# One-hots moved ahead of a head's products, a negation moved to ScalarE, and one chunk summed without a fold

## The chip, the cores and the metric

One core of one Trainium2 chip. The metric is device time in microseconds (us) of one execution, the median of the runs shown. TensorE (PE) multiplies matrices, VectorE (DVE) and ScalarE (ACT) work on tiles, GpSimd (POOL) does elementwise work and issues gathers and scatters, SyncE (SP) issues the other transfers. Each engine runs its own queue of instructions in order; semaphores order the engines against each other.

## What is computed

A long convolution with a state of outer products (an "attention" layer), followed by a mixture of experts; 16 x 128 tokens of width 256:

```python
kv = jnp.einsum('bhil,bhjl->bijhl', k_, v_)              # k = v = ctx; 16 heads of 8 dims, 2 batches, 256 positions
y = irfft(rfft(kv, n=2 * L) * rfft(ssm_kernel, n=2 * L))[..., :L]
out = y + kv * D[None, None, None, :, None]
out = jnp.einsum('bijhl,bhil->bjhl', out, q_)            # q = layernorm(x)
x = x + out
...
xf = layernorm(x).reshape(-1, 256)                       # 2048 tokens
scores = softmax(xf @ gate_w.T)                          # 64 experts
gate_vals, idx = top_k(scores, 6)
buf = jnp.full((64, 128), N).at[fe, pos].set(ft)         # each expert's tokens, at most 128
h = silu(xe @ w1) * (xe @ w3); ye = h @ w2               # routed experts
z = silu(xf @ sw1.T) * (xf @ sw3.T) @ sw2.T              # shared expert
x = x + routed + z
```

The kernel reads the leading axis of 16 as tiles of 128 tokens, and the outer products of a head are symmetric, so it keeps 48 of 64 pairs.

## The kernel before

Tokens come as 16 tiles (t) of 128, in 4 groups (g) of 4 tiles. Each group has 16 heads, so the first stage has 64 steps n, with n = 16 g + d. Four steps make a chunk c = n // 4. Each engine has its own loop over n, written out by hand; the order in that loop is the order of its queue.

In a step n, GpSimd makes the pair products of the head (`products`, L352, two instructions, four heads ahead of TensorE at most). TensorE convolves them with a Toeplitz matrix of the taps (`conv`, L940 to L942) into one of three banks. VectorE multiplies the bank by q (`times_q`, L467, three instructions) into `prod`, and so frees the bank for the convolution three heads on (`y_used`). At the end of a chunk the eight slices of `prod` are folded to four by one addition: for the chunks in `FOLD_BY_DVE` by VectorE (`fold`, L594), for chunks 8, 10, 11, 12 and 14 by GpSimd (`half`, L362), which issues it after the pair products of the next chunk's last head and waits for the fourth head's `y_used`. TensorE then adds up the four slices with the identity matrix (`sum_over_i`, L953), in step 4 c + 6, right after that step's convolution; ScalarE copies the sum out (`evac_o`, L777).

Between the heads of group g the engines work on the tokens of group g - 1 and g - 2. VectorE does so in `between(n)`, after the head's products. For group g - 1: d = 3, 4 residual sums (L476) and statistics, d = 6 moments, d = 11 the largest logits (`largest`, L498) and their negation (`negm`, L504), then in steps 12 to 15 the best six (`best`, `choose`) and the slot numbers (`keys_of`). For group g - 2, in steps 0 to 3: `decode` once, and for each tile the expert one-hot (L566, `e_hot`) and the rank one-hot (L575, `rank_hot`); there are two buffers of each, so the rank one-hot of tile t waits for the table of tile t - 2 (`table_done`). ScalarE scales the expert one-hot by the token number (`hot`, L812), in its own steps d < 4, after the copy of a sum. TensorE multiplies the two into the slot table (`table`, L1032) in steps d = 2 to 5, after that step's convolution and sum. In step d = 3 it transposes the summed output (L977), in steps 10 and 11 the normalised rows (L996) and it multiplies by the gate (`logits`, L1008), in step 15 come the ranks. ScalarE's `softmax` (L799) waits for `negm`, since the exponential has it as bias; the token-group of the last four tiles has its softmax in two halves.

After step 63 a tail follows: the last sum, the last group's normalisation, routing and tables, the first four shared-expert halves. Then `slot_token` is ready, and a third stage runs 64 routed experts with the rest of the shared one: GpSimd gathers an expert's rows and scatters its results back, TensorE multiplies. Its first 14 experts' weights are loaded early, the others as the buffers come free.

So the one-hots of tiles 0 to 3 belong to the steps 32 to 35, those of tiles 4 to 7 to the steps 48 to 51. The fold of chunk 8 is released by the products of step 35, that of chunk 11 by step 47, that of chunk 12 by step 51.

Of the kernel before, what the change touches and what calls it, by code (L numbers as in the profile page):

```python
# [8 lines left out]
ALU = mybir.AluOpType  # L9
ACT = mybir.ActivationFunctionType  # L10
# [3 lines left out]
H, HD = 16, 8  # L14
LB = L // P
TOKENS = B * P
GB = 4
# [6 lines left out]
CH = 4  # L24
# [11 lines left out]
XR = BLK  # L36
YE_R = 8
FOLD_BY_DVE = (0, 1, 2, 3, 4, 5, 6, 7, 9, 13)
WA = 2 * 2 * FI
STEP = 4096.0  # L40
BIG = 1.5 * 2.0 ** 35
# [34 lines left out]
def build(nc, x, ctxT, taps, dskip, gateT, wa, wb, sw13, sw2, sw2t, out):  # L76
# [4 lines left out]
    with stack:  # L81
# [44 lines left out]
        top = sb("top", [P, GB, 8])  # L126
        negm = sb("negm", [P, GB])
# [65 lines left out]
        def YE(i):  # L193
# [19 lines left out]
        kv_ready, conv_done, y_used, pool_half, dve_half, osum_done, o_ready, o_tr = [sem(n) for n in (  # L213
            "kv_ready", "conv_done", "y_used", "pool_half", "dve_half", "osum_done", "o_ready", "o_transposed")]
# [4 lines left out]
        xf_tr, xfT_ready, logit_done, top_done, negm_ready, ex_ready, rsum_ready, score_ready = [sem(n) for n in (  # L219
            "xf_transposed", "xfT_ready", "logit_done", "top_done", "negm_ready", "ex_ready", "rsum_ready", "score_ready")]  # L220
# [15 lines left out]
            return sum(sum_of(d) == i for d in range(e))  # L236

        def folds_before(c, by_dve):
            return sum((d in FOLD_BY_DVE) == by_dve for d in range(c))

        def wait_he(eng, n):

# [64 lines left out]
        def _(pool):  # L307
# [73 lines left out]
            for n in range(NH):  # L381
                if n == H:
                    pool.wait_ge(s_c1, 16)
                products(n)
                if n == H + 1:
                    more_constants()
                if n == H + 4:
                    numbers(expert_no, -1, E)
                if n % CH == CH - 1 and n >= 2 * CH - 1 and n // CH - 1 not in FOLD_BY_DVE:
                    half(n // CH - 1)  # L390
                if n in SCALE_AT:
                    scale1(SCALE_AT.index(n) + 1)
                if n % H == 10 and n > H:
                    scale2(n // H - 1, GB * (n // H - 1), GB * (n // H))
# [48 lines left out]
        def _(dve):  # L443
# [12 lines left out]
            def times_q(n):  # L456
                g, h = divmod(n, H)
                c = n // CH
                dve.wait_ge(conv_done, n + 1)
                if n % CH == 0 and c >= 2:  # L460
                    dve.wait_ge(osum_done, c - 1)
                y = Y[n % len(Y)][:, 0:LA * KV].rearrange("p (a c) -> p a c", c=KV)
                first = y[:, :, 0:ALL].rearrange("p a (i j) -> p a i j", j=HD)
                second = y[:, :, ALL:KV].rearrange("p a (i j) -> p a i j", j=HH2)
                for i, j, yij in ((0, slice(0, HD), first), (HH2, slice(HH2, HD), second),
                                  (HH2, slice(0, HH2), first[:, :, :, HH2:HD].rearrange("p a j i -> p a i j"))):
                    last = dve.tensor_tensor(  # L467
                        prod[:, c % 2, i:i + HH2, :, n % CH, j].rearrange("p i a j -> p a i j"), yij,
                        qT[:, g, :, h * HD + i:h * HD + i + HH2].unsqueeze(3).to_broadcast([P, LA, HH2, j.stop - j.start]),
                        ALU.mult)  # L470
                last.then_inc(y_used, 1)
# [20 lines left out]
            def largest(g, pairs=(0, 1)):  # L492
                for pair in pairs:
                    dve.wait_ge(logit_done, 2 * g + pair + 1 if g == GROUPS - 1 else 2 * g + 2)
                    if g:
                        dve.wait_ge(negm_ready, 2 * g - 1)
                    for j in (2 * pair, 2 * pair + 1):
                        last = dve.max(top[:, j, :], logit(g, j))  # L498
                    last.then_inc(top_done, 1)
                for pair in pairs:  # L500
                    dve.wait_ge(top_done, 2 * g + pair + 1)
                    if g:
                        dve.wait_ge(ex_ready, GB * g)
                    dve.tensor_scalar(negm[:, 2 * pair:2 * pair + 2], top[:, 2 * pair:2 * pair + 2, 0], -1.0, None,  # L504
                                      ALU.mult).then_inc(negm_ready, 1)

            def best(g):
                for j in range(GB):
# [40 lines left out]
            def decode(g):  # L549
                dve.wait_ge(keys_done, g + 1)  # L550
                if g:
                    dve.wait_ge(ehot_ready, GB * g)
                    dve.wait_ge(rhot_ready, GB * g)
                dve.tensor_scalar(kbig[:, :, :], keys[:, :, 0:TOPK], BIG, None, ALU.add).then_inc(decoded, 1)
                dve.wait_ge(decoded, 4 * g + 1)
                dve.tensor_scalar(epart[:, :, :], kbig[:, :, :], -BIG, None, ALU.add).then_inc(decoded, 1)
                dve.tensor_scalar(e6[:, :, :], kbig[:, :, :], -BIG, 1.0 / STEP, ALU.add, ALU.mult).then_inc(decoded, 1)
                dve.wait_ge(decoded, 4 * g + 2)
                dve.tensor_tensor(rank6[:, :, :], keys[:, :, 0:TOPK], epart[:, :, :], ALU.subtract).then_inc(decoded, 1)
# [19 lines left out]
            def onehots(t):  # L579
                expert_onehot(t)  # L580
                rank_onehot(t)
# [45 lines left out]
            def between(n):  # L627
                g, d = divmod(n, H)
                if n in STATS_AT:
                    i = STATS_AT.index(n)  # L630
                    if i == 0:
                        dve.wait_ge(s_x1, 16)
                    stats1((GB + 2 * i, GB + 2 * i + 1))
                    if i % 2:
                        variance1(GB + 2 * i - 2, GB + 2 * i + 2)
                if g == 0:
                    return
                t = GB * (g - 1)
                if g >= 2 and d < 4:
                    if d == 0:  # L640
                        decode(g - 2)
                    onehots(t - GB + d)
                if d in (3, 4):
                    x2(t + 2 * (d - 3))
                    x2(t + 2 * (d - 3) + 1)
                if d in (4, 5):
                    stats2(t + 2 * (d - 4))
                    stats2(t + 2 * (d - 4) + 1)
                if d == 6:
                    moments2(GB * g - GB, GB * g)  # L650
                if d == 11:
                    largest(g - 1)
                if d == 12:
                    best(g - 1)
                if d == 13:
                    choose(g - 1)
                if d == 15:
                    keys_of(g - 1)
# [16 lines left out]
            for n in range(NH):  # L675
                if n == 3:
                    add_diagonal(3)
                    dve.wait_ge(s_tready, H // 4)
                if n == 2 * H:
                    dve.wait_ge(s_setup, 9)  # L680
                if n % H == 0:
                    dve.wait_ge(q_ready, 2 * (n // H) + 2)
                times_q(n)
                if n % CH == CH - 1 and n // CH in FOLD_BY_DVE:
                    fold(n // CH)
                if n == NH - 2:
                    fold_last(slice(0, CH - 1), NH - 1)
                if n == NH - 1:
                    fold_last(slice(CH - 1, CH), NH)
                between(n)  # L690
            g, t = GROUPS - 1, B - GB
# [57 lines left out]
        def _(act):  # L749
# [42 lines left out]
                               ACT.Copy).then_inc(xfT_ready, 1)  # L792

            def softmax(g, tiles=range(GB)):
                act.wait_ge(negm_ready, 2 * g + tiles[-1] // 2 + 1)
                if g:
                    act.wait_ge(replaced, g)
                for j in tiles:
                    act.activation(ex[:, j, :], logit(g, j), ACT.Exp, bias=negm[:, j:j + 1], scale=1.0,  # L799
                                   accum_out=exsum[:, j:j + 1]).then_inc(ex_ready, 1)  # L800
# [58 lines left out]
            for n in range(6, NH):  # L859
                g, d = divmod(n, H)  # L860
# [56 lines left out]
        def _(pe):  # L917
# [24 lines left out]
                pe.matmul(y[:, w:2 * w], lhsT=T[:, h, 0:P], rhs=kv1, start=False, stop=True).then_inc(conv_done, 1)  # L942

            def sum_over_i(c):
                if c in FOLD_BY_DVE:
                    pe.wait_ge(dve_half, folds_before(c, True) + 1)
                else:
                    pe.wait_ge(pool_half, folds_before(c, False) + 1)
                if c:
                    pe.wait_ge(o_ready, c)  # L950
                n = HD // 2
                for i in range(n):
                    last = pe.matmul(OS, lhsT=ident[:, :],  # L953
                                     rhs=prod[:, c % 2, i, :, :, :].rearrange("p a h j -> p (a h j)"),
                                     start=i == 0, stop=i == n - 1)
                last.then_inc(osum_done, 1)
# [265 lines left out]
```

## Time and profile before

| | before |
|---|---|
| median of 3 runs | 407.1 us (406.56 to 407.69) |
| profiled execution, its own time | 405.23 us |
| span of the profiled execution, first to last instruction | 403.3 us |
| mean granted TensorE clock (1.00 is full) | 0.967 |
| TensorE busy | 359.4 us, 89% of the span |
| VectorE busy | 203.4 us, 50% |
| ScalarE busy | 132.5 us, 33% |
| GpSimd busy | 278.7 us, 69% |

The shares are means over three different stages: heads up to about 130 us, the tail to about 153 us, and the experts. A timeline row has start, duration, engine, line, operation, what it writes and reads, its shape and how many instructions were merged; in brackets stands the idle time ahead of it and what ended that. The printed duration of several matmuls holds the last one's tail, which the next instruction overlaps.

### The profile page before, as it was taken

The numbers are of one execution on the slowest core, as the hardware profiler recorded it, in microseconds if no ns is written. First come the engines' busy times: TensorE is split into PE (matmuls) and PEld (weight loads), VectorE is DVE, ScalarE is ACT, GpSimd is POOL, SyncE is SP. The second block draws the span as 40 slices with busy tenths as digits, with TensorE's granted clock in tenths as the row PEclk, the third lists the DMA queues.
The fourth block names the chain that finished last, engine by engine and source line by source line (L and its number), as shares of the span: only waits on it lengthen the run. The fifth ranks groups of instructions, "written<-read, shape, count | busy, mean of one in ns | idle before, by whom it ended". The sixth has DMA issues, their size and how long they took to land.

```text
span 403.3 us, 6364 instructions
## 1 busy us (share of the span) xinstructions
PE 359.4 (89%) x1846; PEld 288.1 (71%) x1846; DVE 203.4 (50%) x646; ACT 132.5 (33%) x393; POOL 278.7 (69%) x306
## 2 busy tenths in 40 slices
PE   1999999899899977999999999799989999999940
PEld 1989998899798753677777667577766767777730
DVE  3698989979988881233333232223323232233224
ACT  4424342232233671323333333233323232323210
POOL 8889775688772206577767887788778778886552
PEclk9999999999999995999999999899999999999985
DMA  8999993001001012599999999999999995554768
GB/s 277 387 340 368 299 287 125 2 2 66 2 0 67 0 66 76 128 297 253 265 256 270 217 276 227 241 251 252 259 225 271 237 262 108 95 89 54 173 210 292
DMA packets 45505, 76.35 MB, mean 189 GB/s; under 512 B 4928, under 2 KB 27968, under 8 KB 45344
## 3 DMA queue, kind: packets, MB, share of 16 engines
q1 hardware_dynamic: 33184, 57.07, 44.1%
q0 software_dynamic: 12288, 18.88, 25.5%
q8 instruction: 16, 0.26, 0.3%
q14 instruction: 17, 0.14, 0.1%
HBM read 58.20 MB, written 17.73 MB: 188 GB/s over the span
## 4 chain that ended last, share of the span: by engine, by line
PE 48%; DMA 21%; DVE 11%; issue 8%; POOL 8%; ACT 2%; SPq 1%; POOLq 0%; DVEq 0%; ACTq 0%
PE bank L1053 14%; DMA routed_sum<-prod,slot_token 10%; PE bank L1090 8%; DMA qT<-token_rows,slot_token 8%; POOL routed_sum L416 6%; PE bank L953 5%; PE bank L940 4%; PE bank L942 3%; PE bank L941 3%; DVE prod L467 3%; POOL qT L406 2%; PE bank L1072 2%; DVE rank_hot L575 2%; PE bank L1100 2%; PE bank L1008 2%
## 5 line engine op out<-in xcount | busy, mean ns | idle before, releaser
L416 POOL DMA_INDIRECT routed_sum<-prod,slot_token x64 | 101.5, 1585 | 39.8 <-issue 14.6
L1053 PE MATMUL bank<-w_sb,xn 128*128 128x352 f32 x256 | 89.0, 470 | 1.5 <-DVE he L608 0.8
L406 POOL DMA_INDIRECT qT<-token_rows,slot_token x64 | 67.9, 1060 | 27.0 <-issue 16.8
L608 DVE TENSOR_TENSOR he<-ge,bank 128x176 f32<-128x176 f32 x93 | 31.1, 338 | 106.6 <-ACT ge L827 83.3
L827 ACT ACTIVATE ge<-bank 128x176 f32<-128x176 f32 x93 | 29.5, 317 | 145.5 <-PE bank L1053 145.5
L352 POOL TENSOR_TENSOR kv<-kT 128x256 f32<-128x256 f32 (+1 forms) x128 | 67.6, 559 | 12.5 <-PE bank L942 12.3
L1090 PE MATMUL bank<-wb_sb,kv 96*128 96x256 f32 x256 | 66.4, 381 | 0.0
L1053 PEld LDWEIGHTS bank<-w_sb,xn 128*128 128x128 f32 x256 | 49.4, 194 | 20.1 <-issue 2.6
L467 DVE TENSOR_TENSOR prod<-bank,qT 128x128 f32<-128x128 f32 (+1 forms) x192 | 50.6, 323 | 7.1 <-PE bank L942 6.0
L619 DVE TENSOR_SCALAR prod<-bank,qT 128x256 f32<-128x256 f32 x64 | 31.0, 484 | 43.5 <-PE bank L1090 36.1
L1090 PEld LDWEIGHTS bank<-wb_sb,kv 96*128 96x128 f32 x256 | 43.6, 190 | 3.5
L940 PE MATMUL bank<-kv,T 128*128 128x192 f32 x128 | 32.8, 339 | 9.5 <-DVE T L668 9.0
L1053 PE MATMUL bank<-sw_sb,kT 128*128 128x352 f32 x128 | 40.8, 459 | 0.0
L1100 PEld LDWEIGHTS bank<-ident,qT 128*128 128x128 f32 x128 | 17.5, 143 | 28.7 <-DMA qT<-token_rows,slot_token 14.8
L1072 PE MATMUL bank<-ident,he 128*96 128x128 f32 (+1 forms) x178 | 33.2, 275 | 0.9 <-issue 0.9
L1100 PE MATMUL bank<-ident,qT 128*128 128x128 f32 x128 | 25.4, 281 | 8.9 <-DMA qT<-token_rows,slot_token 8.9
L941 PE MATMUL bank<-kv,T 128*128 128x192 f32 x128 | 32.0, 332 | 0.0
L942 PE MATMUL bank<-kv,T 128*128 128x192 f32 x128 | 32.0, 332 | 0.0
L1053 PEld LDWEIGHTS bank<-sw_sb,kT 128*128 128x128 f32 x128 | 24.1, 190 | 10.6
L940 PEld LDWEIGHTS bank<-kv,T 128*128 128x128 f32 x128 | 22.5, 198 | 10.3 <-issue 9.8
L953 PE MATMUL bank<-prod,ident 128*128 128x256 f32 x120 | 28.9, 384 | 0.2 <-DVE prod L594 0.2
L844 ACT ACTIVATE xn<-bank 128x256 f32<-128x256 f32 x64 | 24.6, 384 | 12.7 <-PE bank L1100 12.6
(112 smaller groups left out, 451.1 us busy)
## 6 DMA issues: line engine op xcount, KB each, us to landing
w_sb<-in_wa SPq DMA_DIRECT2D x64, 352.0 KB, 5.0
wb_sb<-in_wb SPq DMA_DIRECT2D x64, 192.0 KB, 5.4
routed_sum<-blank SPq DMA_DIRECT2D x2, 2176.0 KB, 21.6
token_rows<-rows SPq DMA_DIRECT2D x16, 160.0 KB, 2.1
T<-in_taps SPq DMA_DIRECT2D x4, 512.0 KB, 7.2
T<-routed_sum SPq DMA_DIRECT2D x4, 512.0 KB, 5.7
X<-in_x SPq DMA_DIRECT2D x1, 1536.0 KB, 13.1
kT<-in_ctx SPq DMA_DIRECT2D x1, 1536.0 KB, 16.3
```

The source lines that it names most:

```text
L352: last = pool.tensor_tensor(kv[:, n % KVR, :, part].rearrange("p a (i j) -> p a i j", i=HH2), kh[:, :, i:i + HH2].unsqueeze(3).to_broadcas ...
L406: pool.indirect_dma_start(out=xe[:, s, :], out_offset=None, in_=xf_dram, in_offset=bass.IndirectOffsetOnAxis(ap=slot_token[:, e:e + 1], ax ...
L416: pool.indirect_dma_start(out=acc_dram[i], out_offset=bass.IndirectOffsetOnAxis(ap=slot_token[:, e:e + 1], axis=0), in_=ye[:, e % YE_R, :] ...
L467: last = dve.tensor_tensor(prod[:, c % 2, i:i + HH2, :, n % CH, j].rearrange("p i a j -> p a i j"), yij, qT[:, g, :, h * HD + i:h * HD + i ...
L940: pe.matmul(y[:, 0:w], lhsT=T[:, h, 0:P], rhs=kv0, start=True, stop=True)
L941: pe.matmul(y[:, w:2 * w], lhsT=T[:, h, P:2 * P], rhs=kv0, start=True, stop=False)
L942: pe.matmul(y[:, w:2 * w], lhsT=T[:, h, 0:P], rhs=kv1, start=False, stop=True).then_inc(conv_done, 1)
L953: last = pe.matmul(OS, lhsT=ident[:, :], rhs=prod[:, c % 2, i, :, :, :].rearrange("p a h j -> p (a h j)"), start=i == 0, stop=i == n - 1)
L1053: last = pe.matmul(HH[u % 2][:, 0:2 * FI], lhsT=xeT[:, e % 2, k, :] if routed else xfT(tile, k), rhs=w_sb[:, e % WR, k * 2 * FI:(k + 1) * ...
L1072: last = pe.transpose(HT(i)[0:rows, k * P:(k + 1) * P], piece, ident[:, :])
L1090: last = pe.matmul(YE(i)[:, 0:L], lhsT=heT[0:FH, i % 2, k, :], rhs=wb_sb[:, e % WR, k, :] if routed else sw2_sb[:, e % 2, k, :], start=k = ...
L1100: last = pe.transpose(XT[e % 2][:, k * P:(k + 1) * P], xe[:, e % XR, k * P:(k + 1) * P], ident[:, :])
```

## The change

Three edits. (1) In groups 2 and 3 the one-hots of the second, third and fourth tile of a group come before the products of their step's head and not after them; those of the first tile, which follow `decode`, stay. (2) The negated maximum is written by ScalarE, at the head of `softmax`, as a copy with scale -1, once per pair of tiles; VectorE's two instructions go, and its wait before the next group's maxima becomes one for the last negation. (3) Chunk 11 is folded by nobody: GpSimd's `half` skips it, TensorE waits for the products themselves and adds up eight slices.

```diff
+UNFOLDED = (11,)
...
         def folds_before(c, by_dve):
-            return sum((d in FOLD_BY_DVE) == by_dve for d in range(c))
+            return sum((d in FOLD_BY_DVE) == by_dve for d in range(c) if d not in UNFOLDED)
...
-                if n % CH == CH - 1 and n >= 2 * CH - 1 and n // CH - 1 not in FOLD_BY_DVE:
+                if n % CH == CH - 1 and n >= 2 * CH - 1 and n // CH - 1 not in FOLD_BY_DVE + UNFOLDED:
                     half(n // CH - 1)
...
                     if g:
-                        dve.wait_ge(negm_ready, 2 * g - 1)
+                        dve.wait_ge(negm_ready, 2 * g)
                     for j in (2 * pair, 2 * pair + 1):
                         last = dve.max(top[:, j, :], logit(g, j))
                     last.then_inc(top_done, 1)
-                for pair in pairs:
-                    dve.wait_ge(top_done, 2 * g + pair + 1)
-                    if g:
-                        dve.wait_ge(ex_ready, GB * g)
-                    dve.tensor_scalar(negm[:, 2 * pair:2 * pair + 2], top[:, 2 * pair:2 * pair + 2, 0], -1.0, None,
-                                      ALU.mult).then_inc(negm_ready, 1)
...
-                if g >= 2 and d < 4:
-                    if d == 0:
-                        decode(g - 2)
-                    onehots(t - GB + d)
+                if g >= 2 and d == 0:
+                    decode(g - 2)
+                    onehots(t - GB)
...
                     dve.wait_ge(q_ready, 2 * (n // H) + 2)
+                if n >= 2 * H and 1 <= n % H < 4:
+                    onehots(GB * (n // H - 2) + n % H)
                 times_q(n)
...
             def softmax(g, tiles=range(GB)):
+                for pair in range(tiles[0] // 2, tiles[-1] // 2 + 1):
+                    act.wait_ge(top_done, 2 * g + pair + 1)
+                    if g:
+                        act.wait_ge(ex_ready, GB * g)
+                    act.activation(negm[:, 2 * pair:2 * pair + 2], top[:, 2 * pair:2 * pair + 2, 0], ACT.Copy, scale=-1.0
+                                   ).then_inc(negm_ready, 1)
                 act.wait_ge(negm_ready, 2 * g + tiles[-1] // 2 + 1)
...
             def sum_over_i(c):
-                if c in FOLD_BY_DVE:
+                if c in UNFOLDED:
+                    pe.wait_ge(y_used, CH * (c + 1))
+                elif c in FOLD_BY_DVE:
                     pe.wait_ge(dve_half, folds_before(c, True) + 1)
                 else:
                     pe.wait_ge(pool_half, folds_before(c, False) + 1)
                 if c:
                     pe.wait_ge(o_ready, c)
-                n = HD // 2
+                n = HD if c in UNFOLDED else HD // 2
```

## Rows read from the trace of the kernel before

**Rows 1.** Stretch, length, busy us of PE, PEld, DVE, ACT, POOL, clock, DMA share

```profile
70.00:78.00 8.00, 6.68 (x52) 6.08 (x53) 8.00 (x19) 2.20 (x5) 4.83 (x6) 1.00 0.01 2
78.00:98.00 20.00, 20.00 (x124) 18.81 (x123) 17.04 (x77) 6.69 (x21) 15.26 (x26) 1.00 0.10 34
98.00:110.00 12.00, 10.31 (x71) 8.90 (x70) 11.93 (x28) 2.73 (x5) 9.67 (x13) 1.00 0.00 1
```

**Rows 2.** The chain of waits, 60 to 153 us: start, duration, engine, tile, line

```profile
106.27 2.65 DVE rank_hot L575
```

**Rows 3.** GpSimd's timeline, groups 2 and 3

```profile
71.95 1.08 POOL L352 TENSOR_TENSOR kv<-kT 128x256 f32<-128x256 f32 x2 [3.03 <-PE bank L942]
74.25 2.40 POOL L362 TENSOR_TENSOR prod<-prod 128x1024 f32<-128x1024 f32 x1 [1.22 <-DVE prod L467]
...
97.10 2.35 POOL L362 TENSOR_TENSOR prod<-prod 128x1024 f32<-128x1024 f32 x1 [0.26 <-DVE prod L467]
...
106.09 2.40 POOL L362 TENSOR_TENSOR prod<-prod 128x1024 f32<-128x1024 f32 x1 [1.22 <-DVE prod L467]
```

**Rows 4.** VectorE's timeline, groups 2 and 3

```profile
69.35 0.55 DVE L575 TENSOR_TENSOR rank_hot<-rank_no,rank 128x768 f16<-128x768 f16 x1
...
72.02 0.76 DVE L566 TENSOR_TENSOR e_hot<-expert_no,e 128x384 f16<-128x384 f16 x1
...
74.37 2.70 DVE L575 TENSOR_TENSOR rank_hot<-rank_no,rank 128x768 f16<-128x768 f16 x1
...
90.69 1.32 DVE L504 TENSOR_SCALAR negm<-top 128x2 f32<-128x2 f32 x2
...
97.91 0.80 DVE L467 TENSOR_TENSOR prod<-bank,qT 128x256 f32<-128x256 f32 x3
...
122.53 0.82 DVE L504 TENSOR_SCALAR negm<-top 128x2 f32<-128x2 f32 x2
```

**Rows 5.** TensorE's timeline, group 2

```profile
72.80 0.70 PE L1032 MATMUL bank<-token_hot,rank_hot 128*128 128x64 f16 x6
...
74.86 0.53 PE L940 MATMUL bank<-kv,T 128*128 128x192 f32 x2
...
77.21 0.70 PE L1032 MATMUL bank<-token_hot,rank_hot 128*128 128x64 f16 x6 [1.18 <-DVE rank_hot L575]
...
78.75 1.89 PE L953 MATMUL bank<-prod,ident 128*128 128x256 f32 x8
80.48 0.49 PE L940 MATMUL bank<-kv,T 128*128 128x192 f32 x2
...
81.45 0.49 PE L940 MATMUL bank<-kv,T 128*128 128x192 f32 x2
```

**Rows 6.** TensorE's timeline, group 3

```profile
99.51 1.99 PE L953 MATMUL bank<-prod,ident 128*128 128x256 f32 x8
102.00 0.70 PE L1032 MATMUL bank<-token_hot,rank_hot 128*128 128x64 f16 x6 [0.50 <-DVE rank_hot L575]
102.52 0.53 PE L940 MATMUL bank<-kv,T 128*128 128x192 f32 x2
...
103.87 1.09 PE L977 MATMUL bank<-ident,o 128*128 128x128 f32 x8 [0.17 <-ACT o L777]
...
106.86 0.53 PE L940 MATMUL bank<-kv,T 128*128 128x192 f32 x2
...
109.05 0.70 PE L1032 MATMUL bank<-token_hot,rank_hot 128*128 128x64 f16 x6 [1.02 <-DVE rank_hot L575]
```

**Rows 7.** The timeline of the tail, VectorE and ScalarE

```profile
141.84 0.17 DVE L504 TENSOR_SCALAR negm<-top 128x2 f32<-128x2 f32 x1
...
146.66 0.20 ACT L897 ACTIVATE silu_table<-halfneg 1x1 f32<-1x1 f32 x1
```

**Rows 8.** Busy time of TensorE by stretches in the tail, its clock, DMA

```profile
143.00:152.00 9.00, 7.69 (x50) 0.97 0.21 75
152.00:161.00 9.00, 6.07 (x15) 0.50 0.29 79
```

## The prediction, made before the change was run

> **What bounds the kernel now.** I read the busy time by stretches first, to find the stage the change touches. The edits act where the heads of groups 1, 2 and 3 are worked on, 40 to 130 us. Where the one-hots of group 2 and of group 3 lie, VectorE is busy nearly all the time and TensorE is not: it lacks 1.32 us in one stretch and 1.69 us in the other, while between them it is busy for the whole of 20 us [rows 1]. The reader should see two engines close to the bound, taking turns. Next I read the chain of waits, for what holds TensorE back there: the longest piece in group 3 is one VectorE instruction, the rank one-hot of a fourth tile, 2.65 us [rows 2]. The timelines say why. A rank one-hot takes 0.55 us when GpSimd is idle; that of tile 3 takes 2.70 us from 74.37 and ends 0.4 us after GpSimd's fold of chunk 8, which had started at 74.25 and took 2.40 us [rows 3, 4]. Tile 7's meets the fold of chunk 12, from 106.09, in the same way [rows 2, 3]. The fold is released by the products of a chunk's fourth head, and the one-hot follows those products, so the two always start together. Not every VectorE instruction suffers: the three head products at 97.91 take 0.80 us in the middle of the fold of chunk 11 [rows 3, 4].
>
> TensorE's timeline gives what this costs. I go by starts, as a printed time holds a tail that the next instruction covers: a folded sum is printed with 1.89 us, but the next head starts 1.73 us after it, and a head's convolution takes 0.97 us, 80.48 to 81.45 [rows 5]. So the convolution at 74.86 ends at 75.83, and the table of tile 3 starts at 77.21: a wait of 1.38 us [rows 5]. In group 3 the sum of chunk 11 starts at 99.51 and ends at 101.24, and the table of tile 4 starts at 102.00: 0.76 us. The convolution at 102.52 ends at 103.49, and the transposes start at 103.87: 0.38 us. The convolution at 106.86 ends at 107.83, and the table of tile 7 starts at 109.05: 1.22 us [rows 6]. These four waits, 3.74 us, are what there is to win.
>
> **One-hots ahead of the products.** Nothing is added or removed; in groups 2 and 3 three pairs of VectorE instructions change places with three heads' products. For tile 3 (and 7) the rank one-hot now runs before the products that release GpSimd's fold, so the fold cannot be ahead of it. VectorE saves 2.70 - 0.55 = 2.15 us a group. The new cost: a one-hot's wait for an earlier table now stands in front of a head's products; queued behind it on VectorE are those products, and the convolution three heads on and the chunk's fold wait for them. Group 2: the table of tile 1 starts at 72.80 and is printed with 0.70 us, so rank one-hot 3 may start at 73.50 and ends at 74.05. TensorE can take its table at 75.83, so the whole 1.38 us goes. The products take 0.80 us to 74.85, the fold 2.40 us to 77.25, and the sum of chunk 8, due at 78.75 - 1.38 = 77.37, finds it done by 0.1 us [rows 3 to 5]. That margin is the thin one. In group 3 the same steps lie between the table of tile 5 and the sum of chunk 12, so the margin is the same.
>
> **Chunk 11 without a fold.** One fold of 2.35 us goes from GpSimd [rows 3]. TensorE multiplies eight slices, not four: another 1.73 us for the second four [rows 5]. This lies on the path, because TensorE has no hole ahead of it. On the other side, the sum starts 1.38 us earlier, at 98.13, and ends at 98.13 + 2 x 1.73 = 101.59. The one-hots of tile 4, which the table at 102.00 waited for, follow heads that also come 1.38 us earlier, so they are ready at 100.62; the 0.76 us goes. The 0.38 us goes too: the transposes need ScalarE's copy of the sum, and a table and a convolution (0.52 and 0.97 us [rows 5, 6]) cover it; ScalarE's queue ahead of it holds only the token copies, which come earlier as well. The 1.22 us goes as in group 2. Group 3 gives 0.76 + 0.38 + 1.22 - 1.73 = 0.63 us; both groups 2.01 us. If the cover of tile 4's one-hots is gone, 0.76 us comes back.
>
> **The negated maximum on ScalarE.** VectorE loses two small instructions a group. In group 2 they took 1.32 us, in group 3 0.82 us [rows 4]. In groups 1 and 2 I count nothing: in group 2 TensorE runs on without a wait [rows 1], and it is the cover; without that cover they are worth up to 1.32 us. At the end of group 3 VectorE does set the pace up to the last sum, but its next products wait for their convolution anyway; between 0 and 0.82 us I take 0.4 us, the middle. In the last group's tail the step is on the path: VectorE's negation takes 0.17 us, ScalarE's smallest instruction 0.20 us [rows 7]. With a hop of up to that size more, the loss is 0.03 to 0.23 us, and I take 0.1 us.
>
> **Sum.** 1.38 + 0.63 + 0.4 - 0.1 = 2.3 us. What follows (the routed experts) waits on this stage and moves as a whole. The profiled execution took 405.23 us (span 403.3) and would take 402.9; the median of the runs shown is 1.9 us above it, 407.1, and goes to 404.8.
>
> **A rule that speaks against it.** An expert one-hot took 0.76 us at 72.02, beside GpSimd's pair products of a head, from 71.95, 1.08 us for two instructions [rows 3, 4]; so it isn't only the fold that holds one up. The Trainium skill, page "SBUF — State Buffer", section "Who interferes with whom", says that a VectorE instruction with both inputs in SBUF and a GpSimd instruction that reads SBUF exclude each other, and that whichever issues first runs to its end while the other blocks. By that the moved one-hots stay exposed to the pair products, which is rival B; the trace agrees in that head products, with one input in PSUM, kept their 0.80 us beside a fold.
>
> **The rivals.** A, the collision only moves: the fold, now released after the one-hots, holds up what VectorE runs next (residual sums, statistics, products). For it: no row here has a residual sum beside a fold. Against it: the products at 97.91. Price: the waits of 1.38 and 1.22 us stay, and the path changes by 1.73 - 0.76 - 0.38 - 0.4 + 0.1 = +0.3 us: 407.4.
>
> B, the thin margins break: a pair product holds the one-hots of tiles 3 and 7 for between half and all of its 1.08 us. Less the margin of 0.1 us, the sums of chunks 8 and 12 come 0.4 to 1.0 us late each, and the gain falls from 2.3 to between 1.5 and 0.3 us: 405.6 to 406.8, in the middle 406.2. For it: the row at 72.02. Against it: those pair products are released by the convolution ahead of the awaited table, and should end before that table does.
>
> C, the other side: TensorE's clock. In the 9 us before 152 it was granted at 0.97 though TensorE was busy for only 7.69 us of them, and in the next 9 us at 0.50, the 1.2 GHz level [rows 8]. If the tail, shifted and with later exponentials, had the fall come at 143, those 7.69 us of work would take twice as long; the 1.31 us of holes takes some, and 6.4 us is left: 404.8 + 6.4 = 411.2. It turns the gain into a loss from a fall some 3 us earlier than now. Against it: the tail's order is untouched.
>
> D, VectorE was the only bound: 2 x 2.15 + 1.32 + 0.82 = 6.4 us come off, 400.7. Against it: TensorE's 20 us without a hole [rows 1].
>
> **How the numbers follow.** Forecast 404.8, chance 0.66 (own range 403.6 to 405.9: the negation's 0 to 0.82 us, the tail's 0.03 to 0.23 us, and half a microsecond either way, the spread of the runs shown, 406.56 to 407.69); B 0.14; A 0.10; C 0.05; D 0.05. The range 403.2 to 406.7 takes in the forecast, most of B and some of what lies towards D; it leaves out A and C. A measurement of this kernel can tell 0.3% from no change, 1.2 us, so faster is below 405.9: the forecast nearly whole, D and a little of B, 0.74. Same: most of A and B and the forecast's upper end, 0.20. Slower: C, 0.06.
>
> **What would show it.** Right: no rank one-hot above 0.9 us in groups 2 and 3; TensorE's waits before the tables of tiles 3 and 7 gone; 16 records, not 8, for the sum of chunk 11, some 3.5 us; four GpSimd folds, not five; the heads' stage shorter by 2 to 2.5 us, and the tail and the experts as long as before. Wrong: a residual sum of several microseconds beside a fold (A); a wait for GpSimd ahead of the sums of chunks 8 and 12 (B); a clock that falls before the last tables (C). If the stage ends earlier as forecast but the run does not, the experts have not moved with it, and my last step is wrong.

## The result and the profile after

The changed kernel took 403.45 us in the median (400.07 to 407.1, 17 runs), the kernel before 407.1 us (403.04 to 409.79, 17 runs beside them). The ratio is 0.9919, with a 95% interval from 0.9891 to 0.9946: 3.3 us less, between 2.2 and 4.4. (Ratios leave out the executions over 1.5% slower than the fastest of their kernel, so they are not quite the quotients of the medians.) The forecast was 404.8, 2.3 us less; the measured median lies in its range of 403.2 to 406.7, but just below the 403.6 at which the forecast's own terms ended, and the gain is 1.0 us larger. The profiled execution of the changed kernel took 405.06 us, hardly less than the 405.23 of before; why that is no contradiction is the second half of this document.

Of the timeline of TensorE after the change, the rows that answer to [rows 5] and [rows 6] (start, duration, line, what is written and read, count, idle time ahead):

```profile
71.50 1.04 PE L981 MATMUL bank<-ident,o 128*128 128x128 f32 x8
...
74.42 0.53 PE L942 MATMUL bank<-kv,T 128*128 128x192 f32 x2
...
75.44 0.70 PE L1036 MATMUL bank<-token_hot,rank_hot 128*128 128x64 f16 x6
75.95 0.53 PE L942 MATMUL bank<-kv,T 128*128 128x192 f32 x2
...
76.98 1.99 PE L957 MATMUL bank<-prod,ident 128*128 128x256 f32 x8
78.81 0.49 PE L942 MATMUL bank<-kv,T 128*128 128x192 f32 x2
...
97.39 3.62 PE L957 MATMUL bank<-prod,ident 128*128 128x256 f32 x16
100.85 0.70 PE L1036 MATMUL bank<-token_hot,rank_hot 128*128 128x64 f16 x6
...
106.33 0.69 PE L1036 MATMUL bank<-token_hot,rank_hot 128*128 128x64 f16 x6
106.84 0.53 PE L942 MATMUL bank<-kv,T 128*128 128x192 f32 x2
...
107.86 1.99 PE L957 MATMUL bank<-prod,ident 128*128 128x256 f32 x8
...
126.54 2.05 PE L974 MATMUL bank<-prod,ident 128*128 128x128 f32 x16
```

No bracket stands behind any of these tables: the four waits of [rows 5, 6] are gone, and the sum of chunk 11 has 16 records. VectorE and GpSimd after the change, the rows that answer to [rows 3] and [rows 4]:

```profile
73.18 0.56 DVE L570 TENSOR_TENSOR rank_hot<-rank_no,rank 128x768 f16<-128x768 f16 x1 [0.23 <-PE bank L1036]
73.65 0.81 DVE L468 TENSOR_TENSOR prod<-bank,qT 128x256 f32<-128x256 f32 x3
74.38 0.75 DVE L477 TENSOR_TENSOR X<-X,bank 128x256 f32<-128x256 f32 x2
...
76.42 0.75 DVE L482 BATCH_NORM_STATS2 st<-X 128x6 f32<-128x256 f32 x2
...
104.06 0.56 DVE L570 TENSOR_TENSOR rank_hot<-rank_no,rank 128x768 f16<-128x768 f16 x1 [0.61 <-PE bank L1036]
```

```profile
74.55 2.38 POOL L363 TENSOR_TENSOR prod<-prod 128x1024 f32<-128x1024 f32 x1 [1.81 <-DVE prod L468]
...
105.43 2.37 POOL L363 TENSOR_TENSOR prod<-prod 128x1024 f32<-128x1024 f32 x1 [1.72 <-DVE prod L468]
```

The rank one-hots of tiles 3 and 7 take 0.56 us instead of 2.7, and the folds begin after the products that follow them. The price is seen too: VectorE waits 0.23 and 0.61 us for a table ahead of them.

To compare kernels I count the stage from VectorE's products of step 31 to the last sum, and the tail from the last sum to VectorE's first instruction on the finished slot table. The step-31 products came at 64.15 us before and at 63.95 after, so 0.20 us is taken off each gain below.

| | before | after | gain less 0.20 | forecast |
|---|---|---|---|---|
| table of tile 3 | 77.21 | 75.44 | 1.57 | 1.38 |
| sum of chunk 11 | 99.51 | 97.39 | 1.92 | 1.38 |
| table of tile 4 | 102.00 | 100.85 | 0.95 | 0.41 |
| sum of chunk 12 | 110.59 | 107.86 | 2.53 | 2.01 |
| last sum (end of the stage) | 129.86 | 126.54 | 3.12 | 2.41 |

### The profile page after: what moved, and what is told of

Its sections match the earlier page's. It is cut to its first block, busy times and chain, and to the rows that moved or that the text cites. A ratio compares the mean times of both kernels' runs of the same rounds, so it can differ in the third digit from the quotient of the medians.

```text
span 403.1 us, 6379 instructions
## 1 busy us (share of the span) xinstructions
PE 363.3 (90%) x1854; PEld 291.1 (72%) x1854; DVE 195.6 (49%) x638; ACT 135.6 (34%) x401; POOL 275.7 (68%) x305
## 4 chain that ended last, share of the span: by engine, by line
PE 67%; DMA 15%; POOL 6%; issue 5%; DVE 5%; ACT 1%; SPq 1%; POOLq 0%; DVEq 0%
PE bank L1057 19%; PE bank L1094 11%; DMA qT<-token_rows,slot_token 8%; PE bank L957 7%; PE bank L942 5%; PE bank L943 5%; PE bank L944 5%; POOL routed_sum L417 4%; DMA routed_sum<-prod,slot_token 4%; PE bank L1076 3%; PE bank L1104 3%; PE bank L1090 2%; PE bank L1012 2%; PE bank L1036 2%; DMA kT<-routed_sum 2%
## 5 line engine op out<-in xcount | busy, mean ns | idle before, releaser
L353 POOL TENSOR_TENSOR kv<-kT 128x256 f32<-128x256 f32 (+1 forms) x128 | 66.6, 550 | 16.2 <-PE bank L944 16.1
L1057 PE MATMUL bank<-sw_sb,kT 128*128 128x352 f32 x128 | 41.9, 468 | 0.0
L957 PE MATMUL bank<-prod,ident 128*128 128x256 f32 x128 | 30.6, 383 | 0.2 <-DVE prod L589 0.2
```

Of the source, the lines that this page charges most:

```text
L353: last = pool.tensor_tensor(kv[:, n % KVR, :, part].rearrange("p a (i j) -> p a i j", i=HH2), kh[:, :, i:i + HH2].unsqueeze(3).to_broadcas ...
L957: last = pe.matmul(OS, lhsT=ident[:, :], rhs=prod[:, c % 2, i, :, :, :].rearrange("p a h j -> p (a h j)"), start=i == 0, stop=i == n - 1)
L1057: last = pe.matmul(HH[u % 2][:, 0:2 * FI], lhsT=xeT[:, e % 2, k, :] if routed else xfT(tile, k), rhs=w_sb[:, e % WR, k * 2 * FI:(k + 1) * ...
```

## Which edit brings what

Five kernels with one or two of the edits, each made by leaving the other edits of the diff out.

**The one-hots alone.** Edit 1 of the change, its new lines (the lines taken out stand in the diff above):

```diff
+                if n >= 2 * H and 1 <= n % H < 4:
+                    onehots(GB * (n // H - 2) + n % H)
                 times_q(n)
```

> Only the one-hots are moved; the negation stays on VectorE and GpSimd folds chunk 11. The stage is counted from VectorE's products of step 31 to the last sum on TensorE: 65.71 us before, 62.59 us with all three edits. Theory (the collision of a rank one-hot with GpSimd's fold was the loss, and the unfolded sum costs TensorE about 0.9 us net): both collisions gone, no rank one-hot above 1 us, table of tile 4 no later than with all three edits, stage 62.2 us, 3.5 us less than before. Rival (leaving out the fold of chunk 11 is what pays, since it frees VectorE's decoding and tile 4's one-hots): stage 63.5 us or more.

Measured: stage 62.45 us, near the theory's 62.2 and not the rival's 63.5; ratio to before 0.9836 (0.9781 to 0.989). The longest rank one-hot took 0.96 us (tile 4's, beside GpSimd's work), all others 0.56 or less. Counted from step 31, the table of tile 4 came 0.47 us earlier than with all three edits.

**The negation alone.** Edit 2, its new lines:

```diff
+                    act.activation(negm[:, 2 * pair:2 * pair + 2], top[:, 2 * pair:2 * pair + 2, 0], ACT.Copy, scale=-1.0
+                                   ).then_inc(negm_ready, 1)
```

> Only the negated maximum moves to ScalarE. Theory: TensorE covers most of it, the stage goes from 65.71 to about 65.1 us, and the collisions of the rank one-hots of tiles 3 and 7 with the folds (2.7 us each) stay. Rival (VectorE is the only bound): the whole 1.32 and 0.82 us come off, stage 63.6 us. In the tail, from the last pair of maxima to the exponential, 0.60 us before: theory 0.65 to 0.7, at most 0.8.

Measured: stage 65.47 us, 0.24 us less than before and not 0.6; the rank one-hots of tiles 3 and 7 took 2.70 us each. From the last pair of maxima to the exponential it took 0.63 us (140.97 to 141.60), 0.03 more than before. Ratio 0.9935 (0.9891 to 0.998).

**The unfolded chunk alone.** Edit 3, its last lines:

```diff
-                n = HD // 2
+                n = HD if c in UNFOLDED else HD // 2
```

> Only chunk 11 is summed without a fold. Rival (sums add up: 1.73 us more on TensorE's path): stage 65.71 + 1.6 = 67.3 us. Theory (in this order VectorE's one-hots were what the tables waited for, and they come earlier without the fold at 97 us): table of tile 4 about 0.8 us later, table of tile 7 about 0.7 us earlier, stage about 65.0 us.

Measured: stage 65.22 us, 0.49 us less than before, so not the 67.3 of the rival; ratio 1.0005 (0.995 to 1.0061), no difference that this can tell. VectorE's timeline of that kernel, tiles 4 and 7:

```profile
99.11 0.17 DVE L555 TENSOR_SCALAR kbig<-keys 128x24 f32<-128x24 f32 x1
...
100.83 0.75 DVE L576 TENSOR_TENSOR rank_hot<-rank_no,rank 128x768 f16<-128x768 f16 x1
...
106.50 2.38 DVE L576 TENSOR_TENSOR rank_hot<-rank_no,rank 128x768 f16<-128x768 f16 x1 [0.25 <-PE bank L1035]
```

The collision of tile 7 stays (2.38 us). In this order VectorE's one-hots are what TensorE waits for, and the decoding ahead of them is quicker without the fold of chunk 11. The first row is a step of that decoding; in the kernel before it stood beside the fold, which ended at 99.45:

```profile
98.63 0.86 DVE L554 TENSOR_SCALAR kbig<-keys 128x24 f32<-128x24 f32 x1
```

Counted from step 31, the table of tile 4 came 0.81 us later for the longer sum, and that of tile 7 still came 0.50 us earlier.

**One-hots and negation, with GpSimd's fold of chunk 11.** The change less edit 3, of which the last lines are shown:

```diff
-                n = HD if c in UNFOLDED else HD // 2
+                n = HD // 2
```

> One-hots moved and negation on ScalarE, but chunk 11 folded by GpSimd as before. Theory: TensorE gets its 1.73 us back, the table of tile 4 then waits for VectorE until about 0.9 us before its time with all three edits, stage 61.7 us (62.59 with all three). Rival (the fold left out pays): stage 63.5 us or more, with the rank one-hot of tile 4 late and TensorE waiting for it longer than the 1.73 us.

Measured: stage 62.13 us, not the 61.7 of the theory, but far from the rival's 63.5; ratio 0.9857 (0.981 to 0.9904). So the third edit costs 0.46 us where the other two are in. VectorE's and TensorE's rows in this kernel, after the fold of chunk 11 from 95.52 to 97.88:

```profile
97.39 0.52 DVE L548 TENSOR_SCALAR kbig<-keys 128x24 f32<-128x24 f32 x1
...
99.86 0.96 DVE L569 TENSOR_TENSOR rank_hot<-rank_no,rank 128x768 f16<-128x768 f16 x1
...
100.97 0.70 PE L1033 MATMUL bank<-token_hot,rank_hot 128*128 128x64 f16 x6 [1.05 <-DVE rank_hot L569]
```

TensorE has its 1.73 us back, but then waits 1.05 us (printed; 1.26 by starts) for tile 4's one-hot. The fold pushes GpSimd's pair products to 97.84 to 101.08, beside the whole of VectorE's decoding: from its first step to the end of the rank one-hot it takes 3.43 us, where it takes 2.49 in the changed kernel, whose pair products end at 98.61. So of the 1.73 us that the fold saves TensorE, 0.46 us is left at the end of the stage.

**One-hots and the unfolded chunk, negation on VectorE.** The change less edit 2:

```diff
-                    act.activation(negm[:, 2 * pair:2 * pair + 2], top[:, 2 * pair:2 * pair + 2, 0], ACT.Copy, scale=-1.0
-                                   ).then_inc(negm_ready, 1)
...
+                    dve.tensor_scalar(negm[:, 2 * pair:2 * pair + 2], top[:, 2 * pair:2 * pair + 2, 0], -1.0, None,
+                                      ALU.mult).then_inc(negm_ready, 1)
```

> One-hots moved and chunk 11 unfolded, the negation left on VectorE. Theory (the negation on VectorE matters only at the end of group 3): all sums up to chunk 13 as with all three edits, last sum 0.4 to 0.6 us later, stage 63.1 us (62.59 with all three). Rival (group 2's counts too): sum of chunk 11 later by up to 1 us, stage 64 us.

Measured: stage 62.89 us. The sums up to chunk 14 came as with all three edits, within 0.01 us; the last sum came 0.30 us later, less than the 0.4 to 0.6 of the theory. VectorE's two negations took 0.64 us at 120.46, beside GpSimd's fold of chunk 14.

Stages together, in us; two profiles of the same kernel agree within 0.01:

| edits | stage |
|---|---|
| none | 65.71, again 65.72 |
| one-hots | 62.45 |
| negation | 65.47 |
| unfolded | 65.22 |
| one-hots, negation | 62.13 |
| one-hots, unfolded | 62.89 |
| all three | 62.59, again 62.58 |

The first edit brings 3.26 us by itself. With it in, the second brings 0.30 to 0.32 us, and the third takes away 0.44 to 0.46 us. The whole times differ from that: by their ratios the one-hots alone and the fold kept stand 3.4 and 2.5 us ahead of all three edits, where the stage accounts for 0.14 and 0.46 us. These two ratios rest on four executions each, measured at another time than the changed kernel's, and what the rest of the difference is was not found.

## What holds the one-hot

To take the fold away from the long one-hot without moving the one-hot, VectorE folded chunks 8 and 12 itself, in the order of before:

```diff
-FOLD_BY_DVE = (0, 1, 2, 3, 4, 5, 6, 7, 9, 13)
+FOLD_BY_DVE = (0, 1, 2, 3, 4, 5, 6, 7, 8, 9, 12, 13)
```

> The order of before, but VectorE itself folds chunks 8 and 12, so GpSimd has no fold at the time of the one-hots of tiles 3 and 7. Theory (the long one-hot is VectorE held by GpSimd's fold): no rank one-hot above 1 us; VectorE pays 1.24 us of folding where it lost 2.15 us, and the tables of tiles 3 and 7 come about 0.9 us earlier each, stage 65.71 - 1.8 = 63.9 us. Rival (these one-hots are long for a reason of their own, as a wait for the table two tiles back): 2.7 us stays, stage 66 us or more.

Measured: no rank one-hot above 0.75 us, so GpSimd's fold was what held it, and not a wait for an earlier table. The stage, though, was 65.14 us, 0.57 less than before and not 1.8. (The kernel ran once, so its 401.34 us decides nothing.) VectorE's timeline of this kernel, then GpSimd's and TensorE's:

```profile
73.57 1.22 DVE L594 TENSOR_TENSOR prod<-prod 128x1024 f32<-128x1024 f32 x1
74.71 0.77 DVE L566 TENSOR_TENSOR e_hot<-expert_no,e 128x384 f16<-128x384 f16 x1
75.40 0.75 DVE L575 TENSOR_TENSOR rank_hot<-rank_no,rank 128x768 f16<-128x768 f16 x1
```

```profile
73.94 3.03 POOL L352 TENSOR_TENSOR kv<-kT 128x256 f32<-128x256 f32 x4 [1.55 <-PE bank L942]
```

```profile
76.30 0.70 PE L1032 MATMUL bank<-token_hot,rank_hot 128*128 128x64 f16 x6 [0.90 <-DVE rank_hot L575]
```

GpSimd's pair products, free of the fold, now run into both one-hots, and TensorE still waits 0.90 us. Four pair products took 3.03 us here, where VectorE's fold was under way when they began, 0.76 us each; six took 2.83 us from 76.87 in the changed kernel, 0.47 us each, beside VectorE's statistics and head products. So each engine holds up the other, as the Trainium skill's page "SBUF — State Buffer", section "Who interferes with whom", has it: of two such instructions the one issued first runs to its end. The page also says that an instruction of VectorE with at most one SBUF input, outside the two-port modes, is not held; the trace after the change agrees, with residual sums of 0.75 us and statistics of 0.75 us for two while the fold from 74.55 ran. One step of the decoding, with a single input, was held all the same (the 0.86 us at 98.63 before, against 0.17); whether it ran in a two-port mode no row shows.

## Why the profile hid the gain

The first profile after the change has a tail of 24.57 us (126.54 to 151.11) where before it took 22.33 (129.86 to 152.19). TensorE's busy time by stretches says what differs; the columns are stretch, length, busy us, granted clock, DMA share, GB/s. After the change:

```profile
126.00:137.00 11.00, 10.28 (x70) 1.00 0.00 1
137.00:144.00 7.00, 6.25 (x24) 0.53 0.27 95
144.00:152.00 8.00, 5.74 (x44) 0.93 0.01 3
152.00:161.00 9.00, 6.64 (x15) 0.50 0.33 92
```

The kernel before, in its first profile:

```profile
137.00:144.00 7.00, 5.39 (x42) 1.00 0.00 0
144.00:152.00 8.00, 6.75 (x47) 0.97 0.24 84
```

A spell of the lower clock level (1.2 GHz) falls on 137 to 144 us. TensorE had waited 0.69 us at 134 for the copied rows, as it also does in the kernel before. The tail is 2.2 us longer. Behind the slot table the changed kernel's profile took 252.0 us and that of before 251.1, so 0.9 us more of the gain went there. Each kernel was profiled once more, to see whether the spell belongs to the change.

> All three edits once more, for a second profile. Theory: the stage is fixed by the order (62.6 us within 0.1), while the second spell of half clock in the tail, 137 to 144 us in the first profile, is not the change's doing and comes at another time or not at all; the tail then takes about 22.4 us where it took 24.6. Rival (the change brings the spell on): it comes again at 137, tail 24.6 us.

Measured: the spell again, at the same place within half a microsecond of the kernel's own steps; tail 24.56 us. The theory missed; on these two profiles alone the change would bear the blame.

> The kernel before once more, for a second profile. Theory: stage 65.7 us within 0.1, tail 22.3 us without a spell ahead of 150 us. Rival (the spell comes and goes in any kernel): a spell in the tail here too, tail 24 us or more.

Measured: a spell here too, though not at the same place and shorter: by single microseconds the clock is at the lower level from about 143.5 to 146.9, where in the changed kernel it was there from 137.4 to 144.2. Tail 24.02 us with the stage at 65.72. The kernel before, second profile:

```profile
137.00:144.00 7.00, 5.37 (x40) 0.97 0.00 0
144.00:152.00 8.00, 6.83 (x35) 0.82 0.24 83
```

So the spell comes and goes in the kernel before with not one instruction different. Of the profiles without a fill it lay in the tail with the one-hots alone, the negation alone, without the negation, in both of all three edits and in one of two of the kernel before, and not with the unfolded chunk alone, with the fold kept or with VectorE's folds.

Every execution, profiled or not, has one figure on this, the granted clock averaged over the whole of it. Its median is 0.967 for all three edits, and 0.966 to 0.970 in the four series of the kernel before. By estimate from the profiles, a spell of 6.8 us at half clock in a span of 403 us lowers that mean by 0.008, which speaks against its falling on nearly every execution of the one kernel and on none of the other.

Next, small products whose results nobody reads were put into TensorE's waits, so that it is busy there. `busy(k)` issues k products of 256 columns in float16; a second argument names the bank that they write. Two places only, with all three edits:

```diff
+            busy(5)
             logits(g, 0)
...
+            busy(6)
             down(1)
```

> All three edits, and of the fill only the 5 products ahead of the last group's logits and the 6 ahead of the second shared-expert product, where TensorE waited at 134 and 140 us. Theory: the spell of half clock at 137 to 144 us is gone, tail about 22.2 us; the fall at 151 us stays, and what follows is as long as without a fill. Rival (the spell does not hang on these waits): it stays, tail 24.5 us.

Measured: no spell in this profile, tail 22.16 us; the fall near 150 us stays. Median 402.53 us, ratio 0.9905 (0.986 to 0.9951). By itself one profile can't tell this from a spell that stays away; and the mean granted clock of the ten executions has the median 0.967, as without a fill. That these two places help in general is not shown. TensorE in that kernel:

```profile
137.00:144.00 7.00, 6.84 (x47) 1.00 0.14 50
144.00:152.00 8.00, 5.59 (x43) 0.83 0.12 43
152.00:161.00 9.00, 6.83 (x15) 0.59 0.39 108
```

Then the fill at all nine places, 8 and 2 more around the tables and 33 from the last table to the second gathered expert:

```diff
+            busy(8)
             table(t)
             table(t + 1)
+            busy(2)
             table(t + 2)
...
+            busy(6, 5)
             hidden_in(3)
+            busy(3, 5)
             down(3)
+            busy(14, 5)
             rows_in(0)
+            busy(4, 5)
             up(F_FIRST)
             rows_in(1)
+            busy(6, 5)
```

With all three edits, and in the kernel before:

> All three edits and the 54 fill products in TensorE's waits. Theory (in both profiles with the three edits alone a spell of half clock fell on the tail, 137 to 144 us, and gave back 2.2 us of the 3.1 us won in the stage): the clock stays at 1.00 through the tail, stage 62.6 us, tail about 22.2 us (24.6 without the fill), the slot table 2.3 us earlier than without the fill. Rival (the tail is longer for a reason in its own order, ScalarE's negation for one): tail 23.5 us or more though the clock stays full.

> The kernel before with the same fill. Theory: stage 65.7 us, tail 22.2 us, clock full to 165 us, some 4 us less after the tail than without the fill; the median lies 3.1 us above that of all three edits with the fill, as the clock no longer differs between the two. Rival (the edits also change what follows the tail): the two medians differ by less than 1.5 or more than 5 us.

Measured: the clock was granted in full through the tail and the first experts in both, and over whole executions it was 0.981 to 0.988, above every execution without a fill (0.951 to 0.975). TensorE's first experts with all three edits, then in the kernel before:

```profile
152.00:161.00 9.00, 8.14 (x47) 1.00 0.45 128
```

```profile
152.00:161.00 9.00, 7.96 (x53) 1.00 0.26 74
```

All three edits: stage 62.58, tail 22.15 us, median 398.2, ratio 0.9817 (0.9743 to 0.9891). Before: stage 65.71, tail 22.32 us, median 402.82, ratio 0.9914 (0.9871 to 0.9957). The two medians lie 4.6 us apart, between the theory's 3.1 and the rival's 5, and the intervals do not tell which; the slot table is 3.30 us earlier in the one than in the other, counted from step 31 (84.73 and 88.03 us, stage and tail together).

The edits with the shortest stage (one-hots, negation, fold kept) with the same fill, so against the kernel above:

```diff
-                n = HD if c in UNFOLDED else HD // 2
+                n = HD // 2
```

> One-hots moved, negation on ScalarE, fold kept, and 54 small products whose results nobody reads put into TensorE's waits of the tail and of the first gathers (about 0.11 us each at full clock), so that TensorE is busy there. Theory: the granted clock stays at 1.00 past 152 us, the first experts' products take 1.19 us and not 2.70, and what follows the tail is shorter by 2 to 3 us; median about 400 us. Rival (the fall does not hang on these waits, or the fill delays the tables): clock falls as before, tail longer by up to 2 us, median 404 us or more.

Measured: median 398.92 us (394.96 to 403.53), ratio 0.9832 (0.9758 to 0.9905), stage 62.10, tail 22.13 us. TensorE's busy time in this kernel:

```profile
152.00:161.00 9.00, 7.98 (x44) 1.00 0.42 123
```

Its first gathered expert's product, four records, starts at 154.08 and prints 1.42 us; in the changed kernel it starts at 157.24 and prints 2.68. The interval overlaps that of all three edits with the fill, so whole times don't say which of the two is the better. Both beat the kernel before. That they beat the changed kernel without a fill is likely from the medians but not shown: the interval of that one begins at 0.9891, and theirs end at 0.9891 and 0.9905. By the stage the one with the fold kept is ahead by 0.48 us.

With the clock out of the way the tail shows the last term. It took 22.32 or 22.33 us in the four kernels that negate on VectorE and have no spell, and 22.13 to 22.16 us in the four that negate on ScalarE. ScalarE's last token copies, first in the kernel before with the fill and then with the fold kept and no fill:

```profile
148.40 1.35 ACT L812 ACTIVATE token_hot<-e_hot,tokval 128x384 f16<-128x384 f16 x2 [0.94 <-DVE e_hot L566]
149.96 0.61 ACT L812 ACTIVATE token_hot<-e_hot,tokval 128x384 f16<-128x384 f16 x1 [0.21 <-PE bank L1032]
150.91 0.61 ACT L812 ACTIVATE token_hot<-e_hot,tokval 128x384 f16<-128x384 f16 x1 [0.33 <-PE bank L1032]
```

```profile
145.09 2.85 ACT L813 ACTIVATE token_hot<-e_hot,tokval 128x384 f16<-128x384 f16 x4 [1.19 <-DVE e_hot L560]
```

The four copies run through where they used to wait for a table ahead of the last. The exponential itself came 0.03 us later: 0.63 us after the start of the last maxima (138.25 to 138.88) with the fold kept, and 0.60 (141.44 to 142.04) in the kernel before. Why 0.03 us of lateness saves a wait of 0.3 us was not tried.

## The prediction, step by step

**The bound and the collision: right.** The long one-hot was VectorE held by GpSimd's fold; moved ahead, it took 0.56 us, and the waits of 1.38 and 1.22 us went.

**Group 2's 1.38 us: mis-sized.** It was 1.57. TensorE also lost 0.2 us ahead of the transposes of step 35, which no bracket in the timeline prints. Before, the convolution ahead of them ends 0.97 us after 70.69 and they start at 71.87; after, it starts at 70.48 and they at 71.50. I had counted only waits that the timeline names. In the kernel before:

```profile
70.69 0.53 PE L940 MATMUL bank<-kv,T 128*128 128x192 f32 x2
...
71.87 1.09 PE L977 MATMUL bank<-ident,o 128*128 128x128 f32 x8
```

The margin of 0.1 us at the sum of chunk 8 was nothing: the fold ended at 74.55 + 2.38 = 76.93, TensorE was free at 75.95 + 0.97 = 76.92, and the sum took 1.83 us to the next head where a sum that does not wait takes 1.73. Chunk 12's was the same (107.80 and 107.81 us).

**Chunk 11: right in its terms, 0.33 us short.** The longer sum cost what was reckoned (97.39 to 100.85 is 3.46, twice 1.73), and the waits behind it went. From the table of tile 3 to the sum of chunk 12 the gain grew from 1.57 to 2.53, by 0.96 and not 0.63: small waits ahead of the sums of chunks 9 and 11, for which the prediction has no term. What I did not see is that the edit loses against its own absence. I credited it with the 0.38 and 1.22 us, which the moved one-hots bring by themselves. What it had to beat was the one wait that is left with the fold kept, at the table of tile 4: 1.26 us (97.98 + 1.73 = 99.71 to 100.97), more than the 0.76 of before, but less than the 1.73 that four more slices cost.

**The negation: 0.4 us forecast, 0.30 to 0.32 measured** by leaving it out or in; the stage's last leg, from the sum of chunk 12 to the last sum, gained 0.59 us in all, and the rest of that came with the one-hots, which alone gain 3.00 us to the sum of chunk 12 and 3.26 to the last. That the negation brings nothing in group 2 held with the one-hots moved: the sums up to chunk 11 came at the same distance from step 31 with and without it, within 0.02 us. In the order of before it did not quite: there the sum of chunk 11 came 0.24 us earlier.

**The tail's -0.1 us: the wrong sign.** The exponential lost 0.03 us as the lower bound said, and the tail gained 0.18 us at the last token copy, a wait I had not looked at.

**Sum.** 3.12 + 0.18 = 3.30 us at a full clock, against 2.3 forecast and 3.3 in the ratio; with an interval from 2.2 to 4.4 us, that the last two agree to a tenth is luck. The mechanism was right; the term that was too small is the waits, 3.74 us as read from brackets and starts of the four places, where some 0.5 us more (0.19 and 0.33) lay up to the sum of chunk 12 at places without a bracket, and some 0.3 us behind it.

**Rivals.** A did not happen: residual sums and statistics beside a fold kept 0.75 us for two. B happened in its smallest form, 0.1 us at each of two sums. C, the clock falling in the tail ahead of 152, did happen in both profiles of the change, at 137 and for 7 us, and took 2.2 us of the 3.1. By the prediction's own sign these profiles looked wrong. A spell falls on the kernel before too, so it does not need the change; whether the change makes it earlier, longer or more frequent is not shown. D is excluded by the stage, which lost 3.1 us and not 6.4.

**Left open.** How often the spell falls on either kernel in executions without a profile is not known; that the ratio gives 3.3 us, and that the mean granted clock agrees, say that it then weighs about the same on both, to within the 1.1 us of the interval. What makes it come in one execution and not in the other of the same kernel was not found. What follows the slot table took from 248.4 to 253.0 us in the profiled executions without a fill, with the same instructions, and this scatter is larger than the change.

## What to carry to other kernels

Where two engines are near the bound, read the slow engine's instruction against its own price elsewhere in the same trace: 2.70 us beside 0.55 us is a collision, and moving a pair of instructions ahead of it can remove it for waits of 0.2 to 0.6 us on the engine that was held up. After such an edit, weigh every companion edit again without it and with it: leaving chunk 11 unfolded gained 0.49 us alone and lost 0.46 us beside the others. And compare two profiles by stages of equal clock, not by their totals, since one spell of half clock hid two thirds of this gain, and the scatter of the experts most of the rest.

## What the runs showed that was not expected

Fifty-four small products that nobody reads, put into TensorE's waits between the last group's logits and the second gathered expert, kept the granted clock at 1.00 past 161 us, where every kernel without the full fill had some 9 to 17 us at half between 148 and 167 us. In the kernel before they brought the ratio 0.9914, nearly what the change brought (0.9919), without touching the work. And the stage, 62 to 66 us long on four engines, repeated within 0.01 us from profile to profile.
